# Attention worked off by pairs of key tiles: eight score matmuls, then the subtractions, then the values of the pair before

### What is the reference?

```python
qkv = x @ qkv_w.T + qkv_b
q, k, v = ...                      # each (heads, N, D)
attn = jnp.einsum('bhnd,bhmd->bhnm', q, k) * SCALE
attn = jax.nn.softmax(attn, axis=-1)
out = jnp.einsum('bhnm,bhmd->bhnd', attn, v)
out = out @ proj_w.T + proj_b
```

### What does the change do?

For each pair of key tiles TensorE now issues the score matmuls of both tiles, then both subtractions of maxima (the wait for the maxima's rows has moved from the scores to the first subtraction), then one rough-score job, then the values of the two tiles of the pair before, then the other rough-score jobs. The order of jobs in the ring changes with it. The jobs themselves, their number and their operands stay.

```diff
--- before.py
+++ after.py
@@ -58,18 +58,17 @@
 
 
 
-SMAX_AFTER = {2: (0,), 3: (1, 2), 4: (3, 4), 5: (5, 6), 6: (7,)}
+SMAX_FIRST = {1: (0,), 2: (3,), 3: (7,)}
+SMAX_LAST = {1: (1, 2), 2: (4, 5, 6)}
 RING = [("project", 0, 0), ("project", 1, 0)] + [("smax", 0, _i) for _i in range(KT)]
 for _h in range(HEADS):
-    for _kt in range(KT):
-        RING.append(("scores", _h, _kt))
-        RING += [("smax", _h + 1, _i) for _i in SMAX_AFTER.get(_kt, ()) if _h + 1 < HEADS]
+    for _p in range(KT // 2):
+        RING += [("scores", _h, 2 * _p), ("scores", _h, 2 * _p + 1)]
+        RING += [("smax", _h + 1, _i) for _i in SMAX_FIRST.get(_p, ()) + SMAX_LAST.get(_p, ()) if _h + 1 < HEADS]
     if _h + 2 < HEADS:
         RING.append(("project", _h + 2, 0))
 RING_AT = {_job: _i for _i, _job in enumerate(RING)}
 
-PV_AFTER = {3: (0, 1), 4: (2,), 5: (3,), 6: (4,), 7: (5,)}
-PV_LAST = (6, 7)
 
 
 class Signal:
@@ -690,13 +689,19 @@
                         bank = ring(("scores", h, kt))
                         if kt == 0:
                             pe.wait_ge(*qk_lo(3 * h + 3))
-                            pe.wait_ge(*mt_dve(5 * h + 5))
                         e = h % 2
                         q = qk_parts[:, e, 0, :]
                         for part in range(2):
                             k = qk_parts[:, e, 1 + part, P * kt:P * kt + P]
                             for j, cs in halves(L1):
                                 pe.matmul(ps[:, bank + j, :], k, q[:, cs], start=part == 0, stop=False)
+
+                    def subtract_maxima(h, kt):
+
+                        bank = 2 * (RING_AT[("scores", h, kt)] % 3)
+                        e = h % 2
+                        if kt == 0:
+                            pe.wait_ge(*mt_dve(5 * h + 5))
                         for j, rows_of in enumerate((LOWER, UPPER)):
                             mm = pe.matmul(ps[:, bank + j, :], neg[rows_of, :], RH[rows_of, e, :], start=False, stop=True)
                         mm.then_inc(s_pe.sem, 1)
@@ -727,18 +732,25 @@
                             values(4 + qt // 2)
                     turn_maxima(0)
                     for h in range(HEADS):
-                        for kt in range(KT):
-                            scores(h, kt)
+                        for p in range(KT // 2):
+                            scores(h, 2 * p)
+                            scores(h, 2 * p + 1)
+                            subtract_maxima(h, 2 * p)
+                            subtract_maxima(h, 2 * p + 1)
                             if h + 1 < HEADS:
-                                for qt in SMAX_AFTER.get(kt, ()):
+                                for qt in SMAX_FIRST.get(p, ()):
                                     smax(h + 1, qt)
-                            for pt in PV_AFTER.get(kt, ()):
-                                times_values(h, pt)
+                            if p:
+                                times_values(h, 2 * p - 2)
+                                times_values(h, 2 * p - 1)
+                            if h + 1 < HEADS:
+                                for qt in SMAX_LAST.get(p, ()):
+                                    smax(h + 1, qt)
                         if h + 1 < HEADS:
                             turn_maxima(h + 1)
                         if h + 2 < HEADS:
                             project_qk(h + 2, between=h)
-                        for pt in PV_LAST:
+                        for pt in (KT - 2, KT - 1):
                             times_values(h, pt)
                         if h == HEADS - 2:
                             sum_exps(h)
```

### Where does the old version spend its time?

One profiled execution on the slowest core, in us unless ns is written; L12 is line 12 of the kernel. 1 busy time (PEld: TensorE's weight loads), 2 busy tenths in 40 slices (PEclk: granted clock), 3 DMA queues, 4 the chain that ended last, 5 costly groups with the idle time before them and its releaser, 6 DMA issues. The chain is left out here.

```text
span 7083.3 us, 56097 instructions
## 1 busy us (share of the span) xinstructions
PE 5798.5 (82%) x17024; PEld 2468.1 (35%) x17024; DVE 5021.5 (71%) x6410; ACT 3306.3 (47%) x5078; POOL 2826.9 (40%) x1988
## 2 busy tenths in 40 slices
PE   6769987699876997779977799777997779977799
PEld 3323433234332343323433234332343323433244
DVE  3995659956598565986569865697647976479764
ACT  2653346533465334653346533465434643356443
POOL 0552415524154342543325433253423534236252
PEclk9889988899988999889988899888998899988999
DMA  3000010000000000000000000000000000000000
GB/s 109 1 0 6 4 56 1 0 6 24 36 1 6 1 24 36 1 6 0 24 36 1 6 1 24 36 1 6 1 24 36 1 6 1 24 36 1 6 1 36
DMA packets 21289, 111.52 MB, mean 16 GB/s; under 512 B 1992, under 2 KB 2912, under 8 KB 16352
## 3 DMA queue, kind: packets, MB, share of 16 engines
q1 hardware_dynamic: 20928, 107.33, 4.1%
HBM read 90.54 MB, written 16.78 MB: 15 GB/s over the span
## 5 line engine op out<-in xcount | busy, mean ns | idle before, releaser
L1312 POOL TENSOR_TENSOR arena<-arena 128x512 f32<-128x512 f32 (+1 forms) x1536 | 1756.3, 1144 | 2592.4 <-DVE arena L1076 1713.7
L1076 DVE TENSOR_TENSOR_SCAN arena<-ps,arena 128x512 f32<-128x512 f32 (+2 forms) x2048 | 1718.1, 860 | 96.0 <-DVE arena L1062 34.3
L1323 POOL TENSOR_TENSOR arena<-arena 128x1024 f32<-128x1024 f32 x448 | 1070.4, 2389 | 1548.6 <-ACT arena L990 1496.8
L569 PE MATMUL ps<-arena,ident 128*128 128x512 f32 (+1 forms) x3072 | 1582.3, 645 | 20.2 <-POOL arena L1312 14.6
L918 ACT ACTIVATE ps<-arena,zero_b,vecs 128x512 f32<-128x512 f32 (+2 forms) x1536 | 1032.4, 678 | 464.6 <-DVE arena L1076 457.2
L553 PE MATMUL ps<-arena,sel 96*128 96x512 bf16 (+2 forms) x768 | 285.6, 374 | 760.8 <-DVE arena L1062 757.2
L990 ACT ACTIVATE arena<-ps,zero_b 128x1024 f32<-128x1024 f32 x512 | 561.9, 1114 | 637.7 <-PE ps L701 625.8
L1062 DVE TENSOR_TENSOR arena<-arena,ps 128x512 f32<-128x512 f32 (+2 forms) x1536 | 827.8, 539 | 10.8 <-PE ps L553 10.7
L569 PEld LDWEIGHTS ps<-arena,ident 128*128 128x128 f32 x3072 | 634.3, 224 | 540.5 <-issue 252.2
L1219 DVE TENSOR_REDUCE maxima<-ps 128x1 f32<-128x1024 f32 x512 | 607.7, 1221 | 253.0 <-PE ps L678 248.4
L699 PE MATMUL ps<-qk_parts 128*128 128x512 f32 x2048 | 629.6, 430 | 24.6 <-DVE arena L1232 14.8
(11 more groups left out here) (151 smaller groups left out, 6757.4 us busy)
## 6 DMA issues: line engine op xcount, KB each, us to landing
arena<-in_x SPq DMA_DIRECT2D x34, 1024.0 KB, 10.2
arena<-in_c SPq DMA_DIRECT2D x16, 1024.0 KB, 6.8
arena<-in_fc SPq DMA_DIRECT2D x8, 2048.0 KB, 13.4
out<-arena SPq DMA_DIRECT2D x32, 512.0 KB, 2.8
arena<-in_proj SPq DMA_DIRECT2D x9, 1024.0 KB, 5.9
arena<-in_fc SPq DMA_DIRECT2D x1, 4096.0 KB
wqkv<-in_qkv SPq DMA_DIRECT2D x1, 3072.0 KB
arena<-in_sel SPq DMA_DIRECT2D x1, 1536.0 KB
```

The source lines that it names most:

```text
L569: pe.matmul(ps[:, Y_BANK[half], 0:g.width], ident[:], HC[:, s % 3, 0:g.width], start=n == 0, stop=n == N_STATE - 1)\
L1076: ins = nc.vector.tensor_tensor_scan(H[:, s % 4, g.n * i:g.n * i + g.n][:, w], ps[:, DECAY_BANK[half], 0:g.n][:, w], DBX[:, s % 3, 0:g.n][ ...
L1312: nc.gpsimd.tensor_tensor(hc, h, c, ALU.mult).then_inc(weighed.sem, 1)
L1323: nc.gpsimd.tensor_tensor(sums, PR[:, 0, :] if kt == 1 else sums, PR[:, i % 4, :], ALU.add).then_inc(den_pool.sem, 1)
```

### How fast was the old version?

| what | value |
| --- | --- |
| TensorE matmuls busy, share of the span | 5798.5 us, 82% |
| VectorE / ScalarE / GpSimd busy | 5021.5 / 3306.3 / 2826.9 us |
| mean granted TensorE clock | 0.91 of full speed |
| L699 exact scores, 2048 matmuls | 629.6 us, 430 ns each |
| L711 times values, 2048 matmuls | 522.5 us, 611 ns each |
| L1323 sums of exponentials, 448 | 1070.4 us, 2389 ns each |
| L1219 maxima, 512 | 607.7 us, 1221 ns each |
| 1550 to 1610 us (attention, second image), TensorE busy | 59.16 of 60.00 us, clock 1.00 |

### Did it help?

The edit cost 0.77% of the run time.

| | median us | runs | ratio to before, 95% interval |
| --- | --- | --- | --- |
| before | 7086.14 (7080.03 to 7092.73) | 4 | |
| after | 7140.74 (7135.82 to 7145.74) | 4 | 1.0077 (1.0059 to 1.0094) |

The change makes the kernel 0.77% slower, 55 us. The profiled executions' spans are 7083.3 us before and 7135.5 us after, 52.2 us apart.

The account below looks back on a forecast made before the run. It took TensorE and GpSimd's sums, with the copy held by them, as nearly level chains bounding each head; 55 us for late sixth sums, +3 us for last heads and -10 us for first heads made +48: 7134 us, range 7085 to 7190.

Parts of the forecast that it names:

- Two chains level before: In a head, TensorE and GpSimd's seven sums (17.55 us) lie almost level; VectorE's 8-column copy is held until GpSimd's running sum ends.
- The other way: Copy not tied to GpSimd, TensorE alone sets the head: 1.2 us saved in 56 heads, 67 us less; faster 0.14.
- Pairing saves 1.2 to 1.5 us of TensorE a head: Fewer groups of scores, subtractions and values, against two more of rough scores, save TensorE 1.2 to 1.5 us a head.
- Scores 6 wait for the maximum of rough job 4: Tile 6's scores wait for that PSUM bank until 1604.1; its exponential starts at 1607.7, GpSimd's sixth sum ends 1.15 us later.
- Six heads of each image lose this, and the last head's first sum comes 0.4 us later: Loss of 1.15 us in six heads of eight images, 55 us; last head's first sum about 0.4 us later, +3 us.
- The first head gains about 10 us in all: At the first head, scores no longer wait for the maxima: about -10 us.
- The sum: Whole kernel: 55 us and 3 us lost, about 10 us gained, +48 us, giving 7134 us; slower 0.74.

### Why was the prediction right, and which of its terms were off?

The prediction was 7134 us, slower; measured were 7140.74 us, against 7086.14 before. The main cause of the slowdown is shown: with the scores of tile 7 ahead of the subtraction of tile 6, and a wait for a PSUM bank before both, the exponential of tile 6 starts 13.05 us after a head's first sum of exponentials instead of 11.29 us, and GpSimd's sixth sum waits 1.68 us for it. A copy on VectorE, held until that sum ends, hands the delay to the turn of the maxima, the projection and the next head. Subtracting the maxima of tile 6 before the scores of tile 7, in the changed kernel, took the time from 7140.74 to 7057.69 us; 62.7 us of that lie in the heads, and the rest outside the attention, under another pattern of the granted clock.

- **Two chains level before (TensorE; GpSimd's sums with the copy held by them).** Right. With the copy replaced in the kernel before by a reduction that isn't held, the instruction fell from 2.3 to 0.16 us and the kernel only from 7084.71 to 7065.01 us. The same exchange in the changed kernel took it from 7140.74 to 7107.11 us, so there the hold does carry a loss. What the prediction left out is a second way: without the hold the late sums still kept the matmuls of the denominators waiting 0.52 us a head.
- **The other way: TensorE alone sets the head, 7019 us.** It fails: TensorE was busy less in each head, and the head got longer.
- **Pairing saves 1.2 to 1.5 us of TensorE a head, of no use.** The direction is right, the size is too high as read from busy time: in a head's period TensorE is busy 29.0 us instead of 29.9 (five heads of the second image), 0.84 us less. Not used at all: the head got 1.47 us longer.
- **Scores 6 wait for the maximum of rough job 4; exponential 6 starts 12.55 to 12.6 us after the first sum, 1.15 us lost a head.** The mechanism is right, the term too small: 13.05 us, and 31.76 - 30.29 = 1.47 us lost. The scores of 6 began 10.36 us after the first sum and not 10.1 as stepped, and with the scores of 7, which wait for the next maximum, took 2.26 us (1608.72 to 1610.98) instead of 2.05. Of the 1.76 us by which the exponential is late against before, 1.13 come from the scores of 7 being ahead (with the subtraction of 6 ahead of them it starts 11.92 us after the first sum), and the other 0.63 from the rest of the order, the bank's wait of 0.86 us among it, less what the grouping saves.
- **Six heads of each image lose this, and the last head's first sum comes 0.4 us later.** The 0.4 us is right: from the seventh head's first sum to the last head's it is 24.86 us instead of 22.96, 1.90 us more, which is 1.47 and 0.43. Left out was the first head, whose period grew too, from 30.91 to 31.53 us: 0.62 us, 5 us in eight images.
- **The first head gains about 10 us in all, as it no longer waits before its scores.** Mis-sized: that wait was worth 3.4 us in each image, 27 us. The 10 us are 1.25 us an image, less even than the 1.84 us that TensorE stood idle there, and the prediction names no clock: TensorE's was at 0.50 for 6 us behind that wait. With this wait alone put back ahead of the scores in the changed kernel, it took 7167.54 us.
- **The sum.** Two terms were too small in opposite directions: the loss in the heads was 79 us of trace time and not 58, the gain outside them 27 us and not 10. That they nearly cancel is luck, and it is why 7134 us lies so near; the range would have held it either way.

### What carries over to other kernels?

Saved time on the busiest engine is worth something only if no other chain is level with it: follow each consumer of the reordered work (here GpSimd's sums) and ask at what time it wants its next operand, before and after. Grouping work for one engine delays the first result of each group by the rest of the group; where a steady consumer has no slack, split that one group: here it was one of four pairs, and 62.7 of the 79.0 us that the heads had lost came back. The kernel then ran 0.36% under the one before, but not through the pairing: its heads still took 2.0 us more an image. By the run with the wait put back, 27 us came from moving one wait behind eight matmuls at the start of each image's attention, where TensorE's clock had fallen. Look at such a stretch by its granted clock too, and not only by its idle time: 1.85 us of idle time were worth 3.4 us. A small VectorE copy from SBUF to SBUF that lies on the critical path beside a stream of GpSimd work can last as long as GpSimd's instruction; the same values by a reduction took 0.16 us.

### What did the runs show of the hardware?

- VectorE's copy of 128x8 values from SBUF to SBUF took 2.31 us before and 1.86 us after beside GpSimd's sums and ended with the running sum; as a reduction it took 0.16 us. The hold works both ways: with the copy no longer held, two of GpSimd's sums took 5.24 us together instead of 4.83, while VectorE's product of rows and mask (both inputs in SBUF) took 0.69 us instead of 1.61. The Trainium skill (SBUF — State Buffer, section Who interferes with whom) says that a VectorE instruction with two inputs in SBUF contends with a GpSimd instruction that reads SBUF; the trace agrees, by these two numbers.
- An idle stretch of 1.84 to 1.85 us on TensorE, with only one transposition of 0.30 us before it, was followed by a low clock in the first head of three kernels: 0.50 in the kernel before, with the copy and with the reduction, and 0.54 to 0.61 over stretches of 2 us in the changed one with the wait put back. In the changed kernel with the reduction, 2.09 us idle ahead of the four matmuls of the denominators were followed by a clock of 0.50 and eight score matmuls at 3.44 us instead of 2.11. Idle stretches of 1.35 us at the turns at the ends of heads in after left it at 1.00.
- Each group of matmuls of one kind costs time beyond its matmuls: four score matmuls step on in 1.13 us (1599.01 - 1597.88, before) and eight in 2.04 us (1595.52 - 1593.48, after), so 0.23 us each and 0.22 us once.
